# Attention scores in three fp16 products instead of one f32 product, with the split of the queries spread over ScalarE and GpSimd

### Which function is being tuned?

```python
xn = _layernorm(x)
phi_q, phi_k = elu(q) + 1, elu(k) + 1          # q, k, v = xn @ W.T, split in heads and chunks
A = where(tril, einsum("bhncd,bhnsd->bhncs", phi_q, phi_k), 0)
num = A @ vh + phi_q @ S_prev                  # S_prev: running sum of phi_k^T v over chunks
den = A.sum(-1) + phi_q @ Z_prev + EPS
attn = (num / den) @ Wp.T + bp
ffn = quantize(xn @ H) @ ternary(weight).T
out = x + attn + ffn
```

### Which lines change?

ScalarE makes a high fp16 part of each chunk's queries (query_high), GpSimd the low part (query_low), in two buffers each. The scores become three fp16 products: k_hi with q_hi, k_hi with q_lo, k_lo with q_hi. On GpSimd the first key sum no longer waits for qz_ready. The low parts of the next group's tiles 2 and 3 move from GpSimd to VectorE. On TensorE the denominators come three matmuls later.

```diff
--- before.py
+++ after.py
@@ -118,6 +118,7 @@
         k_tok = sb("k_tok", [P, TILES, E], F32)
         k_hi, k_lo = sb("k_hi", [P, KC, GROUP], F16), sb("k_lo", [P, KC, GROUP], F16)
         kt_hi, kt_lo = sb("kt_hi", [P, TILES, E], F16), sb("kt_lo", [P, TILES, E], F16)
+        q_hi, q_lo = sb("q_hi", [P, 2, KC, CHUNK], F16), sb("q_lo", [P, 2, KC, CHUNK], F16)
         a_sb = sb("a_sb", [P, KC, HPB * CHUNK], F32)
         s_diag = sb("s_diag", [P, 2, KC * PAIR], F32)
         z_cum = sb("z_cum", [P, KC, GROUP], F32)
@@ -214,6 +215,7 @@
         khi_ready = [sem(f"khi_ready{m}") for m in range(KC)]
         klo_ready = [sem(f"klo_ready{m}") for m in range(KC)]
         k_turned = sem("k_turned")
+        qhi_ready, qlo_ready = sem("qhi_ready"), sem("qlo_ready")
         ktok_ready = sem("ktok_ready")
         kv_full = sem("kv_full")
         s_ready = sem("s_ready")
@@ -447,9 +449,11 @@
                     pool.tensor_tensor(y_lo[:, j % 2, :], y_sb[:, 0, :], y_hi[:, j % 2, :],
                                        ALU.subtract).then_inc(ylo_ready, 1)
 
-                def next_low(t):
-                    pool.wait_ge(xn_ready, TILES * (i + 1) + t + 1)
-                    pool.tensor_tensor(xl[:, t, :], xn[:, t, :], xh[:, t, :], ALU.subtract).then_inc(xlo_ready[t], 1)
+                def query_low(j):
+                    pool.wait_ge(qhi_ready, TILES * i + j + 1)
+                    wait(pool, a_full, TILES * i + j - 1)
+                    pool.tensor_tensor(q_lo[:, j % 2, :, :], phi_q[:, :, cols(j)], q_hi[:, j % 2, :, :],
+                                      ALU.subtract).then_inc(qlo_ready, 1)
 
                 key_low(0)
                 key_low(1)
@@ -457,25 +461,24 @@
                     add_residual(i - 1, TILES - 1)
                 key_low(2)
                 key_low(3)
-                pool.wait_ge(qz_ready, KC * (i + 1))
                 keys_by_token(0)
+                query_low(0)
                 for t in range(TILES):
                     last_butterfly(i, t)
+                query_low(1)
                 if not last:
                     layer_norm_rstd(i + 1)
                 keys_by_token(1)
                 keys_by_token(2)
+                query_low(2)
                 y_low(0)
                 scale_ffn(0)
                 keys_by_token(3)
                 y_low(1)
-                if not last:
-                    next_low(2)
+                query_low(3)
                 scale_ffn(1)
                 add_residual(i, 0)
                 y_low(2)
-                if not last:
-                    next_low(3)
                 scale_ffn(2)
                 add_residual(i, 1)
                 y_low(3)
@@ -596,12 +599,19 @@
                     wait(act, qt_ready[(j + 2) % TILES], 16 * (i + j // 2))
                     act.activation(q16[:, j % 2, :], u_round[:, j, :], ACT.Copy, bias=-ROUND).then_inc(q_cast[j], 1)
 
+                def query_high(j):
+                    if j == 0:
+                        act.wait_ge(q_ready, KC * (i + 1))
+                    wait(act, a_full, TILES * i + j - 1)
+                    act.activation(q_hi[:, j % 2, :, :], phi_q[:, :, cols(j)], ACT.Copy).then_inc(qhi_ready, 1)
+
                 def next_x(t):
                     if not last:
                         layer_norm_apply(i + 1, t, xhi_ready[t])
 
                 hadamard_odd(0)
                 values(0)
+                query_high(0)
                 hadamard_odd(1)
                 act.wait_ge(den_full, i + 1)
                 wait(act, inv_stored, 16 * i)
@@ -609,16 +619,19 @@
                 values(1)
                 hadamard_odd(2)
                 hadamard_odd(3)
+                query_high(1)
                 move_residual()
 
                 round_off(0)
                 values(2)
+                query_high(2)
                 next_x(0)
                 round_off(1)
                 next_x(1)
 
                 y_high(0)
                 values(3)
+                query_high(3)
                 next_x(2)
                 drain_ffn(i, 0)
                 round_off(2)
@@ -843,6 +856,8 @@
                 mask_scores(2)
                 add_projections(i, 0)
                 add_state(2)
+                next_low(2)
+                next_low(3)
                 divide(2)
 
                 mask_scores(3)
@@ -990,9 +1005,9 @@
                 if first:
                     pe.wait_ge(ternt_done, KC)
                 project_v(0)
-                values_part(1, range(0, 1))
+                values_part(1, range(0, 2))
                 denominators()
-                values_part(1, range(1, KC)).then_inc(v_full, 1)
+                values_part(1, range(2, KC)).then_inc(v_full, 1)
                 hadamard(2)
                 hadamard(3)
 
@@ -1001,14 +1016,18 @@
                     if j == 0:
                         pe.wait_ge(u_pairs, 2 * (TILES * i + 2))
                         pe.wait_ge(v_ready, TILES * i + 2)
-                        pe.wait_ge(q_ready, KC * (i + 1))
+                        for m in range(KC):
+                            pe.wait_ge(klo_ready[m], TILES * (i + 1))
                     else:
                         pe.wait_ge(a_ready, 2 * (TILES * i + j))
+                    pe.wait_ge(qlo_ready, TILES * i + j + 1)
                     for m in range(KC):
-                        for h in range(HPB):
-                            rows = slice(h * HEAD_DIM, (h + 1) * HEAD_DIM)
-                            mm = pe.matmul(ps_r[:, h, m * CHUNK:(m + 1) * CHUNK], phi_k[rows, m, cols(j)],
-                                           phi_q[rows, m, cols(j)], start=True, stop=True, skip_group_check=True)
+                        for at, (k_part, q_part) in enumerate(((k_hi, q_hi), (k_hi, q_lo), (k_lo, q_hi))):
+                            for h in range(HPB):
+                                rows = slice(h * HEAD_DIM, (h + 1) * HEAD_DIM)
+                                mm = pe.matmul(ps_r[:, h, m * CHUNK:(m + 1) * CHUNK], k_part[rows, m, cols(j)],
+                                               q_part[rows, j % 2, m, :], start=(at == 0), stop=(at == 2),
+                                               skip_group_check=True)
                     mm.then_inc(a_full, 1)
 
                 def carried_values(j):
```

### What does the profiler show before the change?

One profiled execution on the slowest core, in us unless ns is written; L12 is line 12 of the kernel. 1 busy time (PEld: TensorE's weight loads), 2 busy tenths in 40 slices (PEclk: granted clock), 3 DMA queues, 4 the chain that ended last, 5 costly groups with the idle time before them and its releaser, 6 DMA issues.

```text
span 2011.0 us, 61249 instructions
## 1 busy us (share of the span) xinstructions
PE 1973.5 (98%) x24146; PEld 1060.1 (53%) x24146; DVE 1631.5 (81%) x2446; ACT 1194.0 (59%) x2007; POOL 1342.2 (67%) x1185
## 2 busy tenths in 40 slices
PE   4999999999999999999999999999999999999999
PEld 3555555555555555555555555555555555555555
DVE  7888778878778878788887788787788787888876
ACT  4655656656556656556555566565566565565554
POOL 4666766666766667666667666667666676666675
PEclk8999999999999999999999999999999999999999
DMA  4443334343334334244333343343443343444333
GB/s 153 88 99 89 94 75 115 100 102 92 80 88 113 97 91 103 60 114 105 97 91 88 81 115 98 100 96 75 93 110 97 88 106 61 115 105 98 91 64 86
DMA packets 399770, 191.63 MB, mean 95 GB/s; under 512 B 355968, under 2 KB 356096, under 8 KB 399744
## 3 DMA queue, kind: packets, MB, share of 16 engines
q1 hardware_dynamic: 399744, 191.27, 39.7%
HBM read 72.68 MB, written 34.60 MB: 53 GB/s over the span
## 4 chain that ended last, share of the span: by engine, by line
PE 93%; DVE 4%; issue 1%; DMA 1%; ACT 1%; POOL 1%; SPq 0%; DVEq 0%; POOLq 0%; ACTq 0%
PE ps_r L894 32%; PE ps_o L894 18%; PE ps_r L960 8%; PE ps_o L960 8%; PE ps_r L1010 7%; PE ps_y L1050 6%; PE ps_o L916 6%; PE ps_y L1020 4%; PE ps_t L1038 2%; PE ps_y L951 2%; DVE z_cum L746 1%; PE ps_y L894 1%; DVE phi_k L737 0%; DMA z_cum<-den_rows 0%; DVE w_abs L674 0%
## 5 line engine op out<-in xcount | busy, mean ns | idle before, releaser
L545 ACT ACTIVATE phi_e<-ps_r,g_neg 128x512 f32<-128x512 f32 x256 | 175.8, 687 | 309.2 <-PE ps_r L894 306.7
L803 DVE TENSOR_TENSOR a_sb<-ps_r,causal 128x1024 f32<-128x1024 f32 x256 | 300.6, 1215 | 25.6 <-PE ps_r L1010 25.6
L436 POOL TENSOR_TENSOR k_tok<-kt_hi,kt_lo 128x512 f32<-128x512 f16 x128 | 147.8, 1165 | 222.0 <-DVE z_cum L757 216.3
L442 POOL TENSOR_TENSOR ffn<-ffn,ws_row 128x512 f32<-128x512 f32 x128 | 169.3, 1322 | 173.7 <-ACT ffn L524 173.7
L746 DVE TENSOR_TENSOR_SCAN z_cum<-phi_k,z_carry 128x512 f32<-128x512 f32 x128 | 271.3, 2120 | 8.1 <-DVE phi_k L737 0.6
L397 POOL TENSOR_TENSOR o_sb<-both,xb 128x512 f32<-128x512 f32 x127 | 203.3, 1601 | 68.8 <-DVE both L659 68.8
L524 ACT ACTIVATE ffn<-ps_o,u_max 128x512 f32<-128x512 f32 x127 | 87.1, 686 | 231.1 <-PE ps_o L916 231.1
L430 POOL TENSOR_TENSOR k_lo<-phi_k,k_hi 128x512 f16<-128x512 f32 x128 | 203.8, 1612 | 27.3 <-ACT k_hi L533 27.3
L447 POOL TENSOR_TENSOR y_lo<-y_sb,y_hi 128x512 f16<-128x512 f32 x128 | 148.4, 1159 | 109.3 <-ACT y_hi L588 109.3
L388 POOL TENSOR_TENSOR u_round<-u_pair 128x256 f32<-128x256 f32 x256 | 178.1, 727 | 33.0 <-DVE u_pair L767 33.0
L547 ACT ACTIVATE phi_z<-ps_r,phi_scale,g_qk 128x512 f32<-128x512 f32 x256 | 197.2, 770 | 0.0
(11 more groups left out here) (201 smaller groups left out, 4561.0 us busy)
## 6 DMA issues: line engine op xcount, KB each, us to landing
x_in<-in_L_attn_x_dram SPq DMA_DIRECT2D x32, 1024.0 KB, 5.4
z_cum<-den_rows SPq DMA_DIRECT2D x128, 256.0 KB, 4.5
out_dram<-o_sb SPq DMA_DIRECT2D x31, 1024.0 KB, 4.6
xt_hi<-xh SPq DMA_TRANSPOSE x128, 2.4
xt_lo<-xl SPq DMA_TRANSPOSE x128, 2.4
kt_hi<-k_hi SPq DMA_TRANSPOSE x128, 3.9
kt_lo<-k_lo SPq DMA_TRANSPOSE x128, 3.0
qt<-q SPq DMA_TRANSPOSE x128, 2.4
```

Of the source, the lines that this page charges most:

```text
L436: pool.tensor_tensor(k_tok[:, j, :], kt_hi[:, j, :], kt_lo[:, j, :], ALU.add).then_inc(ktok_ready, 1)
L442: pool.tensor_tensor(ffn[:, j % 2, :], ffn[:, j % 2, :], ws_row[:], ALU.mult).then_inc(ffn_ready, 1)
L545: act.activation(phi_e[:, m % 2, :], ps_p[m % 2], ACT.Relu, scale=g_neg[:, w:w + 1]).then_inc(parts, 1)
L803: dve.tensor_tensor(a_sb[:, 2 * b:2 * b + 2, :].rearrange("p m (h n) -> p h m n", h=HPB), ps_r[:, :, 2 * b * CHUNK:2 * (b + 1) * CHUNK].re ...
```

### What were the times without the change?

| what | value |
|---|---|
| time, median of 3 runs (lowest to highest) | 2010.69 us (2009.64 to 2011.07) |
| the profiled execution's own time | 2012.77 us |
| its span | 2011.0 us |
| TensorE busy | 1973.5 us, 98% |
| VectorE busy | 1631.5 us, 81% |
| ScalarE busy | 1194.0 us, 59% |
| GpSimd busy | 1342.2 us, 67% |
| share of TensorE in the chain that ended last | 93% |
| share of the scores (L1010) in that chain | 7% |

### What was expected?

TensorE, busy 98%, was taken to bound the kernel. A 1.75 us loss at the ternary product less 0.3 us given back by scores, net 1.45 us per group, 32 groups, 46 us, gave 2056 us, range 2022 to 2086 us.

### What happened to the run time?

Run time went up by 0.89%.

| | before | after |
|---|---|---|
| time, median of 4 runs each (lowest to highest) | 2010.88 us (2009.64 to 2012.08) | 2028.64 us (2028.31 to 2029.57) |
| ratio to before, 95% interval | | 1.0089 (1.0072 to 1.0107) |
| profiled span | 2011.0 us | 2027.0 us |
| TensorE busy | 1973.5 us, 98% | 1939.5 us, 96% |
| VectorE busy | 1631.5 us | 1731.5 us |

The kernel became 17.8 us slower, although TensorE, the engine that bounded it, is busy for 34 us less. In the kernel after, L1028 is the scores, L931 the ternary product (L916 before), L576 the drain of v (L573), L455 the query subtraction, L370 rstd (L368), L390 the last Hadamard additions (L388).

The account below looks back on a forecast made before the run.

Parts of the forecast that it names:

- the place: TensorE at the first ternary product, which follows the end of values(3) on ScalarE, behind rstd from GpSimd: loses 1.75 us.
- the size of rstd's delay: On GpSimd, two query subtractions ahead of rstd: the second adds 1.16 us in full, rstd comes about 2.0 us later.
- a loss at the ternary product: On TensorE, per group: rstd's delay of 2.0 us less 0.24 us, 1.75 us lost.
- The slack at the ternary product: On TensorE: the first ternary product follows the end of values(3) by 0.24 us, so rstd lies within 0.24 us of its path.
- The scores: On TensorE, 48 fp16 products per chunk: about 0.95 us instead of 1.10 us, 0.15 us saved per chunk.
- the savings of the first two chunks: On TensorE, scores ahead of the ternary product: not counted; only the last two chunks give back 0.3 us.
- the rest: Low parts moved to VectorE and later denominators: claimed to cost nothing visible.
- The other side: Subtractions fit GpSimd's idle 6.99 us and waits, scores take 0.83 us, 1976 us saved to; chance of faster 0.13.

### Why was the prediction right in direction and too large?

The direction was right, and so was the place. The forecast was 2056 us, 45 us slower; the time is 2028.64 us, 17.8 us slower, within the range of 2022 to 2086 us, but the loss is 27 us smaller than the forecast one.

**Main cause: one subtraction in GpSimd's order.** TensorE loses because GpSimd makes the low part of the second chunk's queries, 1.13 us, ahead of rstd of the next group. ScalarE's next inputs wait for rstd, its drain of the last v tile stands behind them in its order, and that drain frees the bank of the first ternary product. TensorE waits there 43.6 us in 31 groups. That this is the cause, two runs show: the subtraction put alone into the kernel before cost 31.4 us (2042.71 us), with the same wait of 30.1 us; and with rstd made ahead of the second subtraction in the changed kernel, the wait went and the time fell to 1999.70 us. The Trainium skill, PSUM — Partial Sum Buffer, section Engine vs sequencer instructions, says that the queues of ScalarE, VectorE and GpSimd are strictly first in, first out. The trace after agrees: the last product into the bank of that drain ended at 1075.19, but the drain, which needs no rstd, started only at 1076.88, when ScalarE had done the next inputs and the high part of y that stand ahead of it in its program.

**The step that failed: the size of rstd's delay.** The prediction let the delay of both subtractions reach rstd in full: 0.74 us from the first (the Hadamard additions near 1055.9 instead of 1055.16) and 1.16 us from the second, 1.90 us, which it rounded up to 2.0 us. Measured, rstd came 1.26 us later, and with the first subtraction cut to 0.22 us the time stayed at 2028.36 us and rstd moved by 0.01 us: the first cost nothing. It did delay the first Hadamard additions by 0.53 us, but GpSimd had paused 0.89 us before the additions of the next two tiles to wait for VectorE, and that pause shrank to 0.48 us; they started 0.14 us later, and what caused these 0.14 us no run shows. The other 1.12 us of rstd's delay are the second subtraction. The delay of an engine was followed only to its next instruction, when a pause further on in its order could take it up. From this came a loss at the ternary product of 1.75 us in the sum and of 1.18 us in the trace (counted from the drain of the first v tile, 15.12 us before and 16.30 us after).

**Two more terms were mis-sized.** The slack at the ternary product, the part of rstd's delay that TensorE does not feel, was put at 0.24 us, the time from the end of the drain to the product before. But 0.15 us of that passes after the change too, when TensorE waits for the drain. Of rstd's 1.26 us TensorE felt 1.18 us, and with the subtraction put alone into the kernel before 1.06 of 1.13 us, so the slack is about 0.08 us. The scores were estimated at 0.95 us a chunk and take 0.78 us, in the last chunk 0.85 us. So the two chunks behind the wait gave back 0.32 + 0.25 = 0.57 us per group, not 0.30 us. Together: 1.26 - 0.08 - 0.57 = 0.61 us per group instead of 1.45 us, that is the 61.71 us of a group after against 61.10 us before.

**Right: the savings of the first two chunks don't count.** The forecast counted only the scores behind the wait. With f32 scores put back into the changed kernel the time was 2047.47 us, 18.8 us more, while all four chunks at about 0.3 us would have been some 38 us; the wait at the ternary product shrank by 12 us at the same time and ended at the same point, 16.30 us behind the drain of the first v tile.

**Right as far as the runs show: the rest costs next to nothing.** ScalarE's four copies put alone into the kernel before gave 2012.23 us against 2011.36 us, ratio 1.0004 (0.9994 to 1.0014). The low parts moved to VectorE show no wait of TensorE behind them in the trace; no run has them alone.

**The other side did not come about.** It held that the subtractions fit into GpSimd's idle time and that the scores take about 0.83 us, for 1976 us. The scores were even a little quicker, and the first subtraction did fit, but the second did not; with the second moved behind rstd the kernel is faster than before by 11.7 us, held back by the 0.56 us that the scores of the second chunk then wait.

### What carries over to other kernels?

Before work is added to a side engine, look for the instruction behind it in its program order whose result is needed soonest, and follow a delay through every pause on the way: a pause that waits for something else takes the delay up, and only what is left reaches the engine that bounds the kernel. Time saved ahead of a wait that another engine ends is spent in that wait; count only what is saved behind it. When such a wait appears, try the order of the side engine first: here a swap of two adjacent steps turned a loss of 18 us into a gain of 12 us.

### What did the runs show of the hardware?

Four fp16 products on 32 rows each, one per head, start at the spacing of one on all 128 rows. The scores in the timeline after, each row four products:

```profile
1066.03 0.22 PE L1028 MATMUL ps_r<-q_lo,k_hi 32*128 32x128 f16 x4
1066.08 0.22 PE L1028 MATMUL ps_r<-q_hi,k_lo 32*128 32x128 f16 x4
1066.14 0.22 PE L1028 MATMUL ps_r<-q_hi,k_hi 32*128 32x128 f16 x4
```

Four start every 0.055 us, while eight Hadamard products of 128 rows and the same 128 columns took 0.45 us in the chain before, 0.056 us each:

```profile
1056.96 0.45 PE ps_o L894 x8
```

In the chain after, the twelve fours of one chunk take 0.78 us together, 0.065 us each, pauses at their ends included. So three fp16 products do in 0.78 us what one f32 product did in 1.10 us. The Trainium skill, TensorEngine Tiling (Array Packing), section Key Properties, says that different tiles of the array can load weights and multiply in parallel; the trace agrees: one behind the other at 0.055 us each, four would have taken 0.22 us (an estimate from that spacing).

VectorE slowed down beside GpSimd's first key sum, which after the change no longer waits for VectorE. In the timeline after, the last of the four phi_q of a group, which begins while GpSimd makes the key sum (1060.06 to 1061.21), took 1.49 us, and the two ahead of it took 0.73 us. The first of the four took 1.40 us, beside GpSimd's subtractions for the low parts of the keys (k_lo). Before, when the key sum came later and GpSimd was idle, the last one took 0.73 us (the first row is from the timeline before, the others from the one after).

```profile
1052.21 0.73 DVE L737 SCALAR_TENSOR_TENSOR phi_q<-phi_e,phi_scale,phi_z 128x512 f32<-128x512 f32 x1
...
1051.42 3.63 POOL L432 TENSOR_TENSOR k_lo<-phi_k,k_hi 128x512 f16<-128x512 f32 x2
1052.65 1.40 DVE L750 SCALAR_TENSOR_TENSOR phi_q<-phi_e,phi_scale,phi_z 128x512 f32<-128x512 f32 x1
...
1058.20 0.73 DVE L750 SCALAR_TENSOR_TENSOR phi_q<-phi_e,phi_scale,phi_z 128x512 f32<-128x512 f32 x1
...
1060.27 1.49 DVE L750 SCALAR_TENSOR_TENSOR phi_q<-phi_e,phi_scale,phi_z 128x512 f32<-128x512 f32 x1
```

The product for the denominators needs its result. It starts 0.76 us later than before, counted from the drain of the first v tile: 0.65 us are the three matmuls by which it was moved back, and 0.11 us a longer pause of TensorE ahead of it (0.45 instead of 0.34 us). That is as much as VectorE lost (1.49 - 0.73 = 0.76 us); that the one follows from the other is argued, not shown by a run. The Trainium skill, SBUF — State Buffer, section Who interferes with whom, says that a VectorE instruction with two SBUF inputs contends with a GpSimd instruction that reads SBUF. The trace agrees: 1.49 against 0.73 us for the same instruction.
